# Register loops written out as straight-line programs in a four-layer graph network on one core

### What is the reference?

```python
h = relu(layernorm(x)); x = x + L0(h, adj)   # 8 heads of 32, masked softmax attention, output projection
h = relu(layernorm(x)); x = x + L1(h, adj)   # deg * (h @ Wi.T + b) + adj @ (h @ Wj.T)
h = relu(layernorm(x)); x = x + L2(h, adj)   # 4 graph-attention heads of 256, elu, output attention, elu, FFN, norm
h = relu(layernorm(x)); x = x + L3(h, adj)   # one attention of width 128, concatenated with h @ W
```

### Which lines change?

Every `Fori` becomes a Python loop that runs while the program is built. Each engine then has a straight program in which all addresses and all values waited for are constants, and which is longer by the repeated bodies. The work, its order and its semaphores stay as they are.

```diff
 def run_steps(eng, groups, step, turn=2, deepest=3, begun=-2):
-    first = (max(deepest, begun - 1) + turn) // turn * turn
-    for t in range(begun, first):
-        step(Step(t, t % turn, groups))
-    with eng.Fori(first // turn, (groups - 2) // turn) as i:
-        for u in range(turn):
-            step(Step(i * turn + u, u, groups))
-    for t in range((groups - 2) // turn * turn, groups + deepest):
+    for t in range(begun, groups + deepest):
         step(Step(t, t % turn, groups))
...
-            with sp.Fori(2, NG // 2) as i:
+            for i in range(2, NG // 2):
                 for p in range(2):
                     sp.wait_ge(x_loaded[p], i * 16)
-                    sp.dma_start(x_group(i * 2 + p), x_d[:, bass.ds((i * 2 + p) * G, G), :]).then_inc(x_loaded[p], 16)
-            with sp.Fori(0, NG) as g:
+                    sp.dma_start(x_group(i * 2 + p), x_d[:, (i * 2 + p) * G:(i * 2 + p + 1) * G, :]).then_inc(x_loaded[p], 16)
+            for g in range(NG):
                 sp.wait_ge(pre[PHASES - 1].x, g + 1)
-                sp.dma_start(out_d[:, bass.ds(g * G, G), :], x_group(g)).then_inc(out_stored, 16)
+                sp.dma_start(out_d[:, g * G:(g + 1) * G, :], x_group(g)).then_inc(out_stored, 16)
```

### What does the profiler show before the change?

One profiled execution on the slowest core, in us unless ns is written; L12 is line 12 of the kernel. 1 busy time (PEld: TensorE's weight loads), 2 busy tenths in 40 slices (PEclk: granted clock), 3 DMA queues, 4 the chain that ended last, 5 costly groups with the idle time before them and its releaser, 6 DMA issues.

```text
span 1497.3 us, 36080 instructions
## 1 busy us (share of the span) xinstructions
PE 1376.7 (92%) x11645; PEld 1248.9 (83%) x11709; DVE 1257.6 (84%) x3015; ACT 1017.7 (68%) x3245; POOL 362.3 (24%) x683
## 2 busy tenths in 40 slices
PE   7999999999989997999999999999999999976776
PEld 6888888888879995888898988989889898965654
DVE  5788878777667776889999999999999999977787
ACT  5788888888755555667676676766767676646576
POOL 2222222222236661112121121211212121032232
PEclk9999999999989998999999999999999999999899
DMA  7500000000000000000000000000000000001112
GB/s 240 169 1 0 0 0 0 0 0 0 1 1 0 0 1 0 1 1 2 1 0 0 0 0 0 0 0 0 0 0 0 0 0 1 2 8 43 43 60 74
DMA packets 23901, 24.35 MB, mean 16 GB/s; under 512 B 1952, under 2 KB 23200, under 8 KB 23712
## 3 DMA queue, kind: packets, MB, share of 16 engines
q1 hardware_dynamic: 23120, 23.54, 5.0%
q10 hardware_dynamic: 720, 0.07, 0.0%
HBM read 15.21 MB, written 8.39 MB: 16 GB/s over the span
## 4 chain that ended last, share of the span: by engine, by line
PE 61%; ACT 17%; DVE 13%; issue 8%; DVEq 0%; DMA 0%; POOL 0%; ACTq 0%; SPq 0%; POOLq 0%
PE bank L1485 12%; ACT probs L999 11%; PE bank L1511 9%; PE bank L1498 7%; PE bank L1570 3%; PE bank L1283 3%; PE bank L1400 2%; PE bank L1391 2%; PE bank L1446 2%; PE bank L1447 2%; PE bank L1448 2%; PE bank L1561 2%; PE bank L1434 2%; PE bank L1470 2%; DVE probsT L915 2%
## 5 line engine op out<-in xcount | busy, mean ns | idle before, releaser
L999 ACT ACTIVATE probs<-bank,negtop 128x128 f32<-128x128 f32 x512 | 185.0, 412 | 47.9 <-DVE negtop L718 47.9
L323 POOL TENSOR_TENSOR var_eps<-mv,eps_tile 128x2 f32<-128x2 f32 x128 | 49.2, 385 | 538.9 <-DVE mv L309 538.8
L1511 PE MATMUL bank<-wout_hi,headsT_hi 128*128 128x258 f32 x512 | 151.0, 295 | 0.0
L339 ACT ACTIVATE h<-x_all,shift,rstd 128x256 f32 (+1 forms) x256 | 139.9, 598 | 9.8 <-POOL shift L329 9.7
L1511 PE MATMUL bank<-wout_hi,headsT_lo 128*128 128x258 f32 x512 | 144.8, 283 | 0.0
L530 POOL TENSOR_TENSOR var_y<-mv_y,eps_tile 128x2 f32<-128x2 f32 x32 | 16.5, 517 | 529.8 <-DVE mv_y L870 529.8
L1511 PE MATMUL bank<-wout_lo,headsT_hi 128*128 128x258 f32 x512 | 144.5, 282 | 0.0
L1498 PE MATMUL bank<-probsT,whs 128*128 128x128 f32 x1024 | 139.1, 280 | 0.0
L999 ACT ACTIVATION_READ_ACCUMULATOR probs<-bank,negtop 128x1 f32 x512 | 128.9, 252 | 0.0
L1498 PEld LDWEIGHTS bank<-probsT,whs 128*128 128x128 f32 x1024 | 127.2, 195 | 0.5
L1485 PE MATMUL bank<-wh_hi,hT_hi 128*128 128x512 f32 x256 | 107.3, 419 | 1.8 <-ACT probs L1111 1.4
(11 more groups left out here) (233 smaller groups left out, 4612.4 us busy)
## 6 DMA issues: line engine op xcount, KB each, us to landing
x_all<-in_x SPq DMA_DIRECT2D x32, 256.0 KB, 2.8
out_x<-x_all SPq DMA_DIRECT2D x32, 256.0 KB, 2.1
wh<-in_L_gnn_W_heads SPq DMA_DIRECT2D x2, 512.0 KB, 9.3
a_heads<-in_L_gnn_a_heads SPq DMA_DIRECT2D x1, 1024.0 KB, 11.9
wout<-in_L_gnn_W_out SPq DMA_DIRECT2D x1, 1024.0 KB, 10.5
raw<-in_L_gnn_W SPq DMA_DIRECT2D x1, 512.0 KB, 4.5
ffn<-in_L_gnn_w SPq DMA_DIRECT2D x2, 256.0 KB, 6.6
probsT<-in_L_gnn_Wq SPq DMA_DIRECT2D x1, 256.0 KB, 3.7
```

Of the source, the lines that this page charges most:

```text
L323: nc.gpsimd.tensor_tensor(var_eps[:, p, :], mv[:, p, :, 1], eps_tile[:, :], ALU.add).then_inc(s.norm, 1)
L339: last = nc.scalar.activation(h[:, p, c, :], x_all[:, bass.ds(g * G + c, 1), :].rearrange("p a d -> p (a d)"), ACT.Relu, bias=shift[:, p, ...
L999: last = nc.scalar.activation(probs[:, r, i, :], bank[4 + r][:, i * N:(i + 1) * N], ACT.Exp, bias=negtop0[:, r, i:i + 1], scale=float(DH) ...
L1511: last = nc.tensor.matmul(bank[5 + c][:, 0:D + 2], src[:, i, o, c, :], w[:, k, :], start=(k == 0 and src is headsT_hi and w is wout_hi), s ...
```

### What were the times without the change?

| what | before |
|---|---|
| time, median of 3 runs | 1499.25 us |
| span of the profiled execution | 1497.3 us |
| PE busy | 1376.7 us (92%), 11645 instructions |
| VectorE (DVE) busy | 1257.6 us (84%), 3015 instructions |
| ScalarE (ACT) busy | 1017.7 us (68%), 3245 instructions |
| GpSimd (POOL) busy | 362.3 us (24%), 683 instructions |
| chain that ended last, by engine | PE 61%, ACT 17%, DVE 13%, issue 8% |
| fetches of instructions, queues q8 and q14 | 30 and 31 packets, 0.49 and 0.25 MB |

### Did it help?

New time over old: 0.9967, so close to no change.

The changed kernel took 1492.7 us, the median of 7 runs between 1490.99 and 1494.01 us; beside it the kernel before took 1497.56 us (1494.91 to 1500.1 us, 7 runs). The ratio is 0.9967, with a 95% interval of 0.9956 to 0.9978. The kernel is faster by 4.9 us, and the forecast was 1492 us. The profiled executions spanned 1497.3 and 1490.9 us.

A forecast was written before the change was run, and what follows sets the result against it. Half of the time was taken to be layer 2, where TensorE works almost without gaps. The sum was 1499.25 - 5.3 - 0.5 - 1.6 = 1491.9 us, predicted as 1492 us, range 1485 to 1500 us.

The forecast's parts named there:

- Layer 2 gives 5.3 us: Layer 2, 25 steps paced by TensorE: written out, 23.33 us a step in place of 23.54 us, 5.3 us saved.
- The register instructions of ScalarE and VectorE ahead of TensorE's wait: Layer 2 chain: short register instructions ahead of the softmax and the low parts TensorE waits for; within the 5.3 us.
- Layer 0 gives 0.5 us: Layer 0, paced by ScalarE's exponentials: 12.48 us looped against 12.46 us written out, 0.5 us over 26 steps.
- Layer 1 gives nothing: Layer 1: a closed chain of matmuls with no gap, so no gain.
- Layer 3 gives 1.6 us: Layer 3: only 8 looped steps, at the 0.2 us of a layer 2 step, about 1.6 us as an estimate.
- The longer code doesn't stall: Whole kernel: fetches rise several times from 30 packets on one queue; written-out stretches as fast as loops speak against stalls.
- the rival with 0.5 us a step: Layer 2: fetches on the pacing engine cost 0.5 us a step, 14 us over 28 steps, 1506 us; slower: chance 0.10.

### Why was the prediction right?

The forecast was 1492 us, and 1492.7 us were measured, 4.9 us under the kernel before (ratio 0.9967, interval 0.9956 to 0.9978). The main cause is VectorE's program of layer 2: in the looped form, two register instructions in one step and one in the next stood at or behind a wait for VectorE's own last result, just ahead of the update of `x_all`, and cost 0.29 and 0.12 us there. In the 25 steps compared they cost 4.8 us. With VectorE's layer 2 alone written out, and every other loop kept, these steps took 583.61 us in place of 588.56 us, and all written out 583.77 us.

That the time came out to within 1 us is in part luck. The terms of the forecast add up to 7.4 us, and the medians differ by 4.9 us; the forecast took its 7.4 us off 1499.25 us, the median of 3 runs of the kernel before, whose median over 7 runs is 1497.56 us. The large term, layer 2, held, and the two small ones, layers 0 and 3, did not.

- **Layer 2 gives 5.3 us, as a step falls from 23.54 to 23.33 us.** Right: it fell to 23.35 us, which gives 4.8 us. The one written-out step ahead of the loop, in the same kernel, had the pace of the written-out kernel in it, to 0.02 us.
- **The register instructions of ScalarE and VectorE ahead of TensorE's wait are what goes away.** Half right. From the end of TensorE's `L1570` group to ScalarE's last softmax piece is 0.39 us before and after (759.11 to 759.50, and 756.65 to 757.04 us), so ScalarE's register instructions were hidden. VectorE's were not: with its layer 2 alone looped, the steps went back to 23.54 us.
- **Layer 0 gives 0.5 us.** Missed, though small. The 0.5 us rested on one written-out step of 12.46 us, from 386.30 to 398.76 us; the same step took 12.48 us in the changed kernel, and so did the looped steps before. From the row at 74.50 us (now 73.25 us) to that at 386.30 us (now 385.46 us) layer 0 went from 311.80 to 312.21 us, so it lost 0.4 us. ScalarE's exponentials are the largest part of the chain there.
- **Layer 1 gives nothing.** Right in pace; its first aggregation matmul started at 426.6 us and now at 425.2 us, and its last at 558.7 and 555.7 us. The 1.6 us between lie in the first groups: the granted clock from 400 to 440 us was 0.87 before and 0.96 after. In the trace of before a matmul of L1446 to L1448 takes 0.21 us up to 433.2 us, at the lower level of 1.2 GHz, and 0.12 us from 433.4 us on, at 2.4 GHz.
- **Layer 3 gives 1.6 us.** Missed: it gave about 0.4 us. The estimate took the 0.2 us of a layer 2 step for each of 8 looped steps, and here they are lost once in a body of four steps. At a granted clock of 1.00, VectorE's `negtop` of layer 3 came 4.22, 4.05, 4.05, 4.06 and 4.28 us apart in the kernel before (1443.01 to 1463.67 us), and 4.05 to 4.06 us apart in the changed one (1437.37 to 1457.65 us), which is 0.4 us less for the five. The whole stretch from the last full step of layer 2 to the end doesn't show it: 211.2 us before (1286.08 to 1497.3 us), and 211.65 us after (1279.25 to 1490.9 us), with a granted clock of 0.97 before and 0.94 after in its first 54 us.
- **The longer code doesn't stall.** Right. The fetches rose from 0.74 to 2.1 MB, and the steps at 23.33 to 23.37 us leave no room for a stall; the rival with 0.5 us a step did not happen. The Trainium skill, page "Runtime: NRT & Kernel Launch", section "Instruction fetch mechanics", has the next block fetched in sequence while the present one is executed; by that rule, the trace agrees.

The two traces differ by 6.4 us: 1.3 us up to the row of layer 0 at 74.50 us (1.1 of them already in the first row of layer 0, which moved from 35.83 to 34.76 us after a wait of GpSimd of 7.29 us before and 6.36 us after), 1.6 us in layer 1, 4.8 us in layer 2, and against them 0.4 us lost in layer 0, 0.4 us behind layer 2 and 0.3 us net in the transitions from layer 0 to 1 and from 1 to 2. All but layer 2 is not shown to come from the change: in the changed kernel and five others with its program up to the looped steps of layer 2, that layer's step at 648.81 us lay between 647.02 and 652.98 us. Over 66 runs of six kernels, 0.001 less of mean granted clock goes with 0.97 us more time; at equal clock the change gives 5.4 ± 1.1 us, and VectorE's layer 2 alone 5.1 ± 1.1 us.

### What carries over to other kernels?

In this kernel not the number of register instructions in the loop counted, but whether one stood behind a wait at the point where its engine had run dry, on the path that sets the pace: there each took 0.1 to 0.2 us, and most of the others cost nothing that showed. Where a loop is to be kept, working out the value that is waited for earlier in the step won 2.0 us of the 4.7 us between looped and written out, and a constant address ahead of the update (tried in a kernel that leaves out part of the result) won 1.7 us more. The written-out steps of a kernel that is looped in its middle can measure what writing the loop out will give, if the work of the step is the same there: the step ahead of the loop did so for layer 2, and the one behind the loop misled by 0.02 us a step in layer 0. A loss found in one layer says little of another, as layer 3 lost 0.2 us for four steps and layer 2 for each.

### What did the runs show of the hardware?

- A longer loop body can cost more than it saves. With six steps to VectorE's body in layer 2, 459 instructions as built, in place of two steps, 161 instructions, the 25 steps took 594.55 us where the short body took 588.43 us, and the kernel 1506.97 us where 1496.72 us were measured (part of that at a lower clock). At each of three branches back VectorE stood still for 2.0 to 2.1 us, waiting for nothing that the profile shows, while one packet of its program's queue was moved; that queue carried 79 packets in place of 59. The Trainium skill, page "Runtime: NRT & Kernel Launch", section "Instruction fetch mechanics", says that a taken branch whose target is not in the window that is held forces a fetch before execution goes on. The waits of 2.1 us at the branches of the long body agree with it, and so does the short body, which has no such wait; no trace shows what the window holds.
- A stall of VectorE can cost more than its own length. With the first of these waits the step was 3.3 us longer than its neighbours, and with the other two 2.1 us; in the first, TensorE went on at a granted clock of 0.91 (820 to 840 us) in place of 1.00.
- Two copies of a step in one body are not the same program. The first works out more values in registers, and took 23.63 us where the second took 23.47 us.
- At the start of the same body, once the costs ahead of the update were gone, 0.1 us in every second step remained, where two register instructions stand ahead of `probsT`, one with the wait on `y_full`. That these are its cause was not tried by itself.
- In layer 0, five late steps of the kernel before took 12.41 us each (324.24 to 386.30 us, 62.06 us), while those of the changed kernel took 12.48 us. It is the stretch in which VectorE's program is in its loop as well. The kernel with VectorE's layer 2 alone written out, which keeps that loop, has 12.41 us too (323.84 to 385.89 us). Why the looped form is the faster one there stays open; it is worth 0.4 us.
